# A three-block decoder layer on eight cores: query weights in one load, all keys first, the context turned by diagonals

## The chip, the cores and the metric

The kernel runs on all 8 cores of one Trainium2 chip. Each core computes 64 of the 512 output rows and no core talks to another. The metric is the device time of the slowest core in microseconds (us).

## The reference, cut to what matters

```python
def reference(x, ctx_4096, ...):             # x (2, 256, 512), ctx (2, 512, 512), f32
    x = layernorm(x + self_attn(x))          # 32 heads of 16, causal; q, k, v, o: 512x512 with bias
    x = layernorm(x + cross_attn(x, ctx))    # one head of 512; Q and K rmsnormed, values = rmsnorm(ctx) * fn_w
    x = layernorm(x + ffn(x))                # int8-like: per-row scales, gate/up 512 -> 256, silu, down 256 -> 512
    return x
```

For the self attention, scores are (q k) / 4, later keys are masked, and a softmax follows. The cross attention scales every context row by 1 / sqrt(mean square) first, projects it to keys, norms these again, and multiplies the softmax by the normed context rows.

## The kernel before, in words

A core holds one batch's 256 rows of x in transposed form (features on partitions) and owns 64 query rows. Everything is one hand-written order for each engine; semaphores in the dictionary `done` (and `loaded` for transfers) are the only coupling. Nothing is scheduled by a planner.

- **Loads.** SP issues transfers in the order `first` (blocks 0 and 2), `small`, three `rest` blocks, `wv`, `ctx`, `xwk`, `rows`, `wo`, `xwq`, and the weights of the last block. ACT issues `first` blocks 1 and 3. A `first` block k holds x's k-th 128 features, and the columns of key and query weights for the first 128 outputs; `rest` block c holds the c-th 128 outputs of both.
- **Self attention.** For each of 4 output chunks c TensorE (PE) forms keys (256 columns, `key_product`, L207) and queries (64 columns, `query_product`, L211), ACT copies the keys out, DVE spreads the queries over heads (`spread_queries`, L610), PE forms the scores of two quads of four heads (`scores`, L238), DVE masks them and takes the maximum (`mask_scores`, L619), ACT takes the exponentials (`exps`, L500). Then the values (`values`, L245). `turn_probs` (L262) transposes the probabilities, `turn` copies them out (ACT the even quads, DVE the odd ones, L627), `mix` (L275) multiplies them by the values, `select_heads` (L637 to L640) picks each head's part and divides by the softmax sum, `project_out` (L314) applies wo.
- **Context.** ACT squares the four tiles of context rows (L545) and forms the 1 / rms, DVE scales the rows by it (L689), PE transposes them (`turn_context`, L286), ACT and DVE split the result in a high and a low f32r part (`context_high`, `context_low`, L631), and `cross_keys` (L306) forms the keys in three passes of four products each for every chunk f. POOL forms the low part of the weights (L807), and multiplies the context rows by fn_w (L813), and the weights of the last block by their scales.
- **Rest.** Additions of x + bias and of a bias of the queries are products with an identity (L385, L390) accumulated in PSUM; the residual of the second block is a product with a diagonal matrix of the softmax sums (L439). Three layernorms use `statistics` and `cross_stats`, since a row lies on two partitions. `keep_busy` (L203) issues products of zeros while PE waits.

## Time and profile before

| what | us |
|---|---|
| median of 3 runs | 95.22 (94.82 to 95.4) |
| the profiled execution | 95.86 |
| its span, slowest core (core 5) | 94.1 |
| spans of the 8 cores | 90.1 to 94.1 |
| PE busy | 79.2 |
| VectorE (DVE) busy | 42.6 |
| ScalarE (ACT) busy | 30.5 |
| GpSimd (POOL) busy | 21.4 |

Lines L... are lines of the kernel before. A row of a timeline gives start, duration, engine, line, operation, what is written from what, the shapes and how many instructions it stands for; in brackets is the idle time of the engine before it and what ended it. An f32 product is recorded as two matmul instructions, a transpose as one. PEclk is the granted TensorE clock in tenths, one digit for each 2.35 us.

### The profile page before, as it was taken

The numbers are of one execution on the slowest core, as the hardware profiler recorded it, in microseconds if no ns is written. First come the engines' busy times: TensorE is split into PE (matmuls) and PEld (weight loads), VectorE is DVE, ScalarE is ACT, GpSimd is POOL, SyncE is SP. The second block draws the span as 40 slices with busy tenths as digits, with TensorE's granted clock in tenths as the row PEclk, the third lists the DMA queues.
The fourth block names the chain that finished last, engine by engine and source line by source line (L and its number), as shares of the span: only waits on it lengthen the run. The fifth ranks groups of instructions, "written<-read, shape, count | busy, mean of one in ns | idle before, by whom it ended". The sixth has DMA issues, their size and how long they took to land.

```text
span 94.1 us, 1325 instructions; the slowest of 8 cores (90.1 to 94.1 us)
## 1 busy us (share of the span) xinstructions
PE 79.2 (84%) x490; PEld 55.3 (59%) x490; DVE 42.6 (45%) x125; ACT 30.5 (32%) x86; POOL 21.4 (23%) x30
## 2 busy tenths in 40 slices
PE   6939899999999905999997999999969997695740
PEld 4538677787444605597674648667637676383430
DVE  0000204372456199749976832633123038867140
ACT  2200203854749991526040201303453020241020
POOL 6400000000000099708999950000000000000000
PEclk9996558999999995559999999999999999999998
DMA  1999999999999998960000000000000000000001
GB/s 34 196 272 305 303 307 320 348 348 320 342 341 316 143 278 169 260 152 0 0 0 0 7 0 0 0 0 0 7 0 0 0 0 0 0 7 0 0 0 56
DMA packets 3030, 11.36 MB, mean 121 GB/s; under 512 B 336, under 2 KB 848, under 8 KB 2256
## 3 DMA queue, kind: packets, MB, share of 16 engines
q1 hardware_dynamic: 2736, 10.75, 39.0%
q10 hardware_dynamic: 288, 0.52, 2.4%
q8 instruction: 4, 0.07, 0.3%
q14 instruction: 2, 0.02, 0.0%
HBM read 11.15 MB, written 0.13 MB: 120 GB/s over the span
## 4 chain that ended last, share of the span: by engine, by line
PE 60%; DVE 13%; ACT 10%; DMA 9%; issue 4%; SPq 1%; DVEq 0%
PE bank L306 11%; PE bank L314 10%; DMA rest_sb<-rest 9%; PE bank L207 8%; PE bank L203 4%; DVE fn_sb L689 4%; PE bank L238 4%; PE bank L286 3%; PE bank L275 3%; PE bank L211 3%; ACT junk_sb L545 3%; PE bank L262 2%; PE bank L458 2%; ACT probs_sb L500 2%; PE bank L245 2%
## 5 line engine op out<-in xcount | busy, mean ns | idle before, releaser
L306 PE MATMUL bank<-fn_hl_sb,xwk_hl_sb 128*128 128x512 f32 x48 | 12.9, 407 | 0.0
L203 PE MATMUL bank<-zeros_sb 128*128 128x256 bf16 x81 | 11.9, 304 | 0.9 <-DVE zeros_sb L660 0.9
L807 POOL TENSOR_TENSOR xwk_hl_sb<-xwk_sb,xwk_hl_sb 128x512 fp32r<-128x512 f32 x4 | 5.5, 1402 | 29.5 <-ACT xwk_hl_sb L491 29.5
L203 PEld LDWEIGHTS bank<-zeros_sb 128*128 128x128 bf16 x81 | 8.6, 112 | 3.2 <-DVE zeros_sb L660 0.9
L306 PEld LDWEIGHTS bank<-fn_hl_sb,xwk_hl_sb 128*128 128x128 f32 x48 | 8.5, 188 | 2.4 <-issue 0.9
L619 DVE CUSTOM_DVE_ANT_0 probs_sb<-bank,small_sb 128x128 f32<-128x128 f32 (+1 forms) x16 | 4.8, 354 | 10.3 <-PE bank L238 10.3
L500 ACT ACTIVATE probs_sb<-probs_sb,neg_max_sb 128x128 f32<-128x128 f32 (+1 forms) x16 | 7.1, 443 | 5.1 <-DVE neg_max_sb L619 5.1
L207 PE MATMUL bank<-first_sb,rest_sb 128*128 128x256 f32 x24 | 7.7, 475 | 0.4 <-DMA rest_sb<-rest 0.4
L245 PE MATMUL bank<-wv_sb,first_sb 128*128 128x512 f32 x16 | 7.4, 602 | 0.0
L207 PEld LDWEIGHTS bank<-first_sb,rest_sb 128*128 128x128 f32 x24 | 5.4, 238 | 1.4 <-DMA rest_sb<-rest 0.6
L286 PE MATMUL bank<-ident_sb,fn_sb 128*128 128x128 f32 x16 | 3.4, 388 | 3.3 <-DVE fn_sb L689 3.3
L813 POOL TENSOR_TENSOR fn_sb<-fn_sb,fnw_rows_sb 128x512 f32<-128x512 f32 x4 | 5.1, 1304 | 3.4 <-PE bank L286 3.4
L491 ACT ACTIVATE k_t_sb<-bank,small_sb 128x256 f32<-128x256 f32 x4 | 1.9, 474 | 11.7 <-PE bank L207 11.7
L521 ACT ACTIVATE rest_sb<-bank,small_sb 128x512 f32<-128x512 f32 x4 | 2.8, 688 | 8.7 <-PE bank L306 8.2
L817 POOL TENSOR_TENSOR gu_sb<-gu_sb,s_gu_rows_sb 128x512 f32<-128x512 f32 x4 | 5.0, 1291 | 0.0
L286 PEld LDWEIGHTS bank<-ident_sb,fn_sb 128*128 128x128 f32 x16 | 3.0, 213 | 3.4 <-issue 3.4
L275 PE MATMUL bank<-probs_t_sb,v_sb 128*64 128x256 f32 (+1 forms) x32 | 4.2, 387 | 1.0 <-DVE probs_t_sb L627 1.0
L207 PE MATMUL bank<-first_sb 128*128 128x256 f32 x8 | 3.6, 543 | 1.5 <-DMA first_sb<-first 1.5
L487 ACT ACTIVATE st_sb<-st_sb 128x1 f32<-128x1 f32 x3 | 0.9, 294 | 12.3 <-DVE st_sb L656 12.3
L689 DVE TENSOR_SCALAR fn_sb<-fn_sb,ctx_rms_sb 128x512 f32<-128x512 f32 x4 | 3.7, 985 | 2.5 <-ACT ctx_rms_sb L488 2.5
L245 PEld LDWEIGHTS bank<-wv_sb,first_sb 128*128 128x128 f32 x16 | 2.9, 190 | 3.2 <-issue 3.2
L647 DVE TENSOR_SCALAR first_sb<-bank,small_sb,qkw_sb 128x512 f32<-128x512 f32 x4 | 3.2, 811 | 2.4 <-PE bank L306 1.6
(151 smaller groups left out, 125.1 us busy)
## 6 DMA issues: line engine op xcount, KB each, us to landing
rest_sb<-rest SPq DMA_DIRECT2D x3, 512.0 KB, 9.4
wv_sb<-wv SPq DMA_DIRECT2D x1, 1024.0 KB, 13.2
fn_sb<-ctx_rows SPq DMA_DIRECT2D x1, 1024.0 KB, 15.0
xwk_sb<-xwk SPq DMA_DIRECT2D x1, 1024.0 KB, 18.0
wo_sb<-wo SPq DMA_DIRECT2D x1, 1024.0 KB, 21.2
xwq_sb<-xwq SPq DMA_DIRECT2D x1, 1024.0 KB, 24.1
gu_sb<-w_gate_up SPq DMA_DIRECT2D x1, 1024.0 KB, 29.0
rows_sb<-rows SPq DMA_DIRECT2D x1, 704.0 KB, 19.7
```

The lines of the kernel that those rows point to most:

```text
L203: pe.matmul(dst[:, 0:2 * P], zeros[:].to_broadcast([P, P]), zeros[:].to_broadcast([P, 2 * P]), start=True, stop=True)
L207: return pe.matmul(k_bank[c % 2][:, 0:L], w_keys(k, c), x_t(k), start=(k == 0), stop=(k == KC - 1))
L245: ins = pe.matmul(v_bank[t][:], x_t(k)[:, t * P:(t + 1) * P], wv[:, k], start=(k == 0), stop=(k == KC - 1))
L275: ins = pe.matmul(sums, v[:, k, n * QROWS:(n + 1) * QROWS], probs_t[:, n % 4, k * 2 * P:(k + 2) * P if k == 0 else 3 * P], start=(k == 0), ...
L286: ins = pe.transpose(x_bank[d % 2][:, block(s)], fn[:, s, block(d)], ident[:])
L306: ins = pe.matmul(x_bank[f % 2][:], xwk_hl[:, s, k, block(f)], fn_hl[:, m, k], start=(i == 0), stop=(i == len(steps) - 1))
L314: ins = pe.matmul(dst[side(g), 0:F2], stationary, moving[:, half(g)], start=first_one, stop=last_one)
L500: ins = act.activation(probs[:, n, place], probs[:, n, place], ACT.Exp, scale=-1.0, bias=neg_max[:, n, kt:kt + 1], accum_out=den[:, n, kt: ...
L689: dve.tensor_scalar(fn[:, s], fn[:, s], ctx_rms[:, s:s + 1], None, ALU.mult).then_inc(done["fn"], 1)
L807: pool.tensor_tensor(xwk_hl[:, 1, k], xwk[:, k], f32(xwk_hl[:, 0, k]), ALU.subtract).then_inc(done["xwk_lo"], 1)
L813: pool.tensor_tensor(fn[:, s], fn[:, s], fnw_rows[:], ALU.mult).then_inc(done["fn_w"], 1)
L817: pool.tensor_tensor(gu[:, k], gu[:, k], s_gu_rows[:], ALU.mult).then_inc(done["gu_scaled"], 1)
```

## The change

- **Queries.** The query weights are one 1 MB tile `wq`, loaded after all key weights. The own 64 rows are the stationary operand and the result has rows on partitions (`q_bank`); DVE copies it out (`q_rows`) and PE transposes two blocks (`turn_queries`) from which `spread_queries` reads. The own rows lie side by side in the middle of x (`x_own`), so the order of the keys is another and the mask has three blocks of its own.
- **Keys.** A `first` block holds x and the key weights of two chunks; `rest` is one transfer of the other two. All four `first` blocks are issued by SP. All keys stand in four banks before the queries. The start's products of zeros are 32 instead of 17.
- **Values** are formed between the scores of the chunks.
- **Context.** It stays unscaled in `ctx_rows`. ACT squares it between the exponentials. POOL forms four diagonal matrices of 1 / rms (`diag`), and `turn_context` multiplies rows by diagonal (a plain f32 product). ACT scales the rows for the values later (`normalise_context`).
- **Identity products.** L385, L390 and L439 are gone: DVE adds x + bias to the projection, the bias in the copy of the queries, and the residual with the softmax sum (`z`), which comes as a 257th column of ones in `fn`. The squares of the keys are summed by DVE for three chunks, so that two of four `key_norms` remain.
- **Order.** Some `cross_keys` parts move, 10 instead of 14 zero products stand in the softmax, 8 instead of 4 ahead of the second statistics; the last block's `unscale` product comes after the transpose of `qi`.

```diff
-        first, rest = sb("first", [KC, L + 2 * P]), sb("rest", [KC - 1, 2, KC, P])
+        first, rest = sb("first", [KC, L + F2]), sb("rest", [KC, F2])
...
-            load("first0", first[:, 0], a["first"][0])
-            load("first2", first[:, 2], a["first"][2])
+            for k in range(KC):
+                load(f"first{k}", first[:, k], a["first"][k])
             load("small", small[:], a["small"])
-            for c in range(1, KC):
-                load(f"rest{c}", rest[:, c - 1].rearrange("p w k f -> p (w k f)"), a["rest"][c - 1])
+            load("rest", rest[:], a["rest"])
+            load("wq", wq[:], a["wq"])
             load("wv", wv[:], a["wv"])
-            load("ctx", fn[:], a["ctx_rows"])
+            load("ctx", ctx_rows[:], a["ctx_rows"])
...
+            def turn_queries():
+                for b in range(BLOCKS):
+                    pe.wait_ge(done["q_rows"], BLOCKS if b else 1)
+                    pe.transpose(qt_bank[b][:, 0:P], q_rows[:, block(b)], ident[:]).then_inc(done["q_turned"], 1)
...
             def turn_context(d):
                 if d == 0:
-                    pe.wait_ge(done["masked"], QUADS)
-                    pe.wait_ge(done["fn"], ST)
+                    pe.wait_ge(done["diag"], ST)
+                    pe.wait_ge(done["v_dve"], 1)
+                if d == 1:
+                    pe.wait_ge(done["v_act"], 1)
                 if d >= 2:
                     pe.wait_ge(done["fn_lo"], d - 1)
                 for s in range(ST):
-                    ins = pe.transpose(x_bank[d % 2][:, block(s)], fn[:, s, block(d)], ident[:])
+                    ins = pe.matmul(x_bank[d % 2][:, block(s)], ctx_rows[:, s, block(d)], diag[:, s], start=True, stop=True)
...
             turn_probs(0)
             turn_probs(1)
-            spread_rden()
             turn_context(0)
             turn_context(1)
-            pe.wait_ge(done["v_dve"], 1)
-            pe.wait_ge(done["v_act"], 1)
+            spread_rden()
             mix(0)
...
-            pe.matmul(o_bank[:, 0:F2], ident[:], xbo[:], start=True, stop=False)
             pe.wait_ge(loaded["wo"], 16)
-            project_out(0)
-            project_out(1)
-            project_out(2)
-            pe.matmul(xq_bank[:, 0:F2], ident[:], rows[:, ROW_XBQ:ROW_XBQ + F2], start=True, stop=False)
-            project_out(3)
-            cross_keys(2, 0, 4)
+            for c in range(KC):
+                project_out(c)
+            cross_keys(2, 0, 8)
             cross_stats(1, norm_bank)
-            cross_keys(2, 4, 12)
+            cross_keys(2, 8, 12)
+            cross_keys(3, 0, 4)
...
-                    ins = by_half(av_bank, prob_t[:, b, h], fn[:, 2 * h + b], (b, h) == (0, 0), False)
-            pe.wait_ge(done["own_den"], 1)
-            pe.matmul(av_bank[:, 0:F2], own_den[:], x2[:], start=False, stop=True).then_inc(done["av_summed"], 1)
-            keep_busy(4, xqt_bank[1])
+                    for g in range(2):
+                        ins = pe.matmul(av_bank[side(g), 0:F2 + 1], prob_t[:, b, h], fn[:, 2 * h + b, g],
+                                        start=(b, h) == (0, 0), stop=(b, h) == (1, 1))
+            ins.then_inc(done["av_summed"], 1)
+            keep_busy(8, busy_bank)
...
+            pe.wait_ge(done["qi"], 1)
+            pe.transpose(qit_bank[:].bitcast(BF16)[:, 0:P], qi[:], ident_b[:]).then_inc(done["qi_turned"], 1)
             pe.wait_ge(done["x3"], 1)
             pe.wait_ge(done["unscale"], 1)
             pe.matmul(down_bank[:, 0:F2], unscale[:], x3[:], start=True, stop=False)
-            pe.wait_ge(done["qi"], 1)
...
+            def square_sum(f):
+                if f > 1:
+                    dve.wait_ge(done["k_acc"], f - 1)
+                dve.tensor_tensor(k_sq[:, 0], k_sq[:, 0], k_sq[:, f], ALU.add).then_inc(done["k_acc"], 1)
...
-            statistics(2, av_bank[:, 0:F2], norm_bank)
-            own(normalise(x3b[:], av_bank[:, 0:F2]))
+            own(dve.scalar_tensor_tensor(z[:], x2[:], av_bank[:, F2:F2 + 1], av_bank[:, 0:F2], ALU.mult, ALU.add))
+            dve.bn_stats(bn, z[:]).then_inc(done["stats"], 1)
...
+            pool.wait_ge(done["rms"], 1)
+            for s in range(ST):
+                pool.tensor_scalar(diag[:, s], ident[:], ctx_rms[:, s:s + 1], None, ALU.mult).then_inc(done["diag"], 1)
             for k in range(KC):
                 pool.wait_ge(done["xwk_hi"], k + 1)
...
```

PE at the start, from the last `first` product on (the banks are PSUM, `first_sb` holds x). Before:

```order
L211 MATMUL bank<-first_sb 128x64
L207 MATMUL bank<-first_sb,rest_sb 128x256 x4
L238 MATMUL bank<-k_t_sb,q_heads_sb 128x128 x2
L238 MATMUL bank<-k_t_sb,q_heads_sb 128x256 x2
L211 MATMUL bank<-first_sb,rest_sb 128x64 x4
```

Now, from the first real product on:

```order
L210 MATMUL bank<-first_sb 128x256 x8
L210 MATMUL bank<-first_sb,rest_sb 128x256 x8
L310 MATMUL bank<-wq_sb,first_sb 64x256 x8
L238 MATMUL bank<-wv_sb,first_sb 128x512
L220 MATMUL bank<-ident_sb,q_rows_sb 128x128 x2
L238 MATMUL bank<-wv_sb,first_sb 128x512
L231 MATMUL bank<-k_t_sb,q_heads_sb 128x128 x2
L231 MATMUL bank<-k_t_sb,q_heads_sb 128x256 x2
```

The first scores (L238 before, L231 now) stood after 8 key products and one chunk's queries; now they stand after all 16 key products, all queries, and half of the first block of values, so behind the transfers of `wq` and `wv`.

ACT from the last exponentials to the copy of the values. Before:

```order
L500 ACTIVATE probs_sb,den_sb<-probs_sb,neg_max_sb 128x256
L545 ACTIVATE junk_sb,ctx_ss_sb<-fn_sb 128x512 x4
L487 ACTIVATE ctx_log_sb<-ctx_ss_sb,st_sb 128x4
L488 ACTIVATE ctx_rms_sb<-ctx_log_sb 128x4
L491 ACTIVATE xwk_hl_sb<-xwk_sb 128x512 x2
L491 ACTIVATE v_sb<-bank 128x512
```

Now, from the fourth square (L512) on:

```order
L512 ACTIVATE junk_sb,ctx_ss_sb<-ctx_rows_sb 128x512
L481 ACTIVATE ctx_log_sb<-ctx_ss_sb,st_sb 128x4
L482 ACTIVATE ctx_rms_sb<-ctx_log_sb 128x4
L494 ACTIVATE probs_sb,den_sb<-probs_sb,neg_max_sb 128x128
L494 ACTIVATE probs_sb,den_sb<-probs_sb,neg_max_sb 128x256
L485 ACTIVATE xwk_hl_sb<-xwk_sb 128x512
L494 ACTIVATE probs_sb,den_sb<-probs_sb,neg_max_sb 128x128
L494 ACTIVATE probs_sb,den_sb<-probs_sb,neg_max_sb 128x256
L485 ACTIVATE xwk_hl_sb<-xwk_sb 128x512
L494 ACTIVATE probs_sb,den_sb<-probs_sb,neg_max_sb 128x128
L494 ACTIVATE probs_sb,den_sb<-probs_sb,neg_max_sb 128x256
L485 ACTIVATE v_sb<-bank 128x512
```

The squares and the 1 / rms stood after all eight quads' exponentials; they now stand ahead of the last three, and the same 8 exponentials, 4 squares, 2 weight copies and the copy of v are still one sequence on ACT, with the copy of v last.

## Rows read from the trace of the kernel before

**Rows 1.** Spans of two cores and their mean granted clock.
```profile
core 0: 90.1 us, clock 0.977
core 5: 94.1 us, clock 0.923
```

**Rows 2.** The page, core 5, 40 slices: granted clock in tenths, GB/s moved.
```profile
PEclk9996558999999995559999999999999999999998
GB/s 34 196 272 305 303 307 320 348 348 320 342 341 316 143 278 169 260 152 0 0 0 0 7 0 0 0 0 0 7 0 0 0 0 0 0 7 0 0 0 56
```

**Rows 3.** Timeline of core 5, PE, up to the context: start, duration, what, [idle before].
```profile
0.93 3.73 PE L203 MATMUL bank<-zeros_sb 128*128 128x256 bf16 x17 [0.93 <-DVE zeros_sb L660]
...
6.17 0.70 PE L207 MATMUL bank<-first_sb 128*128 128x256 f32 x2 [1.51 <-DMA first_sb<-first]
...
10.77 3.78 PE L207 MATMUL bank<-first_sb,rest_sb 128*128 128x256 f32 x8 [0.38 <-DMA rest_sb<-rest]
...
20.04 1.95 PE L207 MATMUL bank<-first_sb,rest_sb 128*128 128x256 f32 x8
...
22.77 1.10 PE L211 MATMUL bank<-first_sb,rest_sb 128*128 128x64 f32 x8
...
25.57 0.93 PE L238 MATMUL bank<-k_t_sb,q_heads_sb 64*128 64x128 f32 x8
...
32.43 0.69 PE L253 MATMUL bank<-spread_sb,small_sb 128*64 128x64 f32 x16
...
36.39 1.94 PE L286 MATMUL bank<-ident_sb,fn_sb 128*128 128x128 f32 x8 [3.27 <-DVE fn_sb L689]
```

**Rows 4.** Core 0's timeline, PE: the first context turns and the second mix.
```profile
33.49 1.06 PE L286 MATMUL bank<-ident_sb,fn_sb 128*128 128x128 f32 x8 [3.27 <-DVE fn_sb L689]
...
38.58 0.87 PE L275 MATMUL bank<-probs_t_sb,v_sb 128*64 128x256 f32 x8
```

**Rows 5.** Core 5's timeline, PE: the second mix.
```profile
42.50 0.87 PE L275 MATMUL bank<-probs_t_sb,v_sb 128*64 128x256 f32 x8
```

**Rows 6.** The load of wv: SP's issue (timeline), and issue to landing (page).
```profile
4.20 0.67 SPq L175 DMA_DIRECT2D wv_sb<-wv  x1
...
wv_sb<-wv SPq DMA_DIRECT2D x1, 1024.0 KB, 13.2
```

**Rows 7.** ACT in the chain of core 5 (start, duration, what).
```profile
27.21 1.86 ACT probs_sb L500 x8
...
30.47 0.73 ACT junk_sb L545 x2
```

**Rows 8.** Timeline of core 5: ACT's weight copies, DVE's and POOL's nearest operations.
```profile
3.18 0.45 POOL L804 TENSOR_TENSOR both_sb<-dup_sb 128x128 f32<-128x128 f32 x1
...
29.39 0.69 DVE L684 TENSOR_TENSOR spread_sb<-small_sb,rden_sb 128x512 f32<-128x512 f32 x1
...
32.42 1.13 ACT L491 ACTIVATE xwk_hl_sb<-xwk_sb 128x512 fp32r<-128x512 f32 x2
...
36.63 1.21 DVE L692 TENSOR_TENSOR own_rden_sb<-bank,small_sb 128x1024 f32<-128x1024 f32 x1
```

**Rows 9.** The page: POOL's low part of the weights (busy us, mean ns).
```profile
L807 POOL TENSOR_TENSOR xwk_hl_sb<-xwk_sb,xwk_hl_sb 128x512 fp32r<-128x512 f32 x4 | 5.5, 1402 | 29.5 <-ACT xwk_hl_sb L491 29.5
```

**Rows 10.** The chain of core 5 from the projection to the end.
```profile
53.49 0.43 PE bank L385 x2
...
55.37 0.63 PE bank L390 x2
...
65.29 2.31 PE bank L314 x20
...
70.47 1.59 PE bank L203 x14
...
74.58 0.64 PE bank L439 x2
...
86.98 0.67 PE bank L466 x2
```

More of the change, by code:

```diff
@@ L112, in decoder_core @@
         rstd, ln_log = col(), col()
-        q_ss, rho_log, rho, top, nm, xden, eps_den = (col() for _ in range(7))
+        q_ss, rho_log, rho, top, nm, eps_den = (col() for _ in range(6))
         am, am_clip, sc, iv = (col(2) for _ in range(4))
@@ L234, in scores @@
                     pe.wait_ge(done["masked"], 2 * c - 2)
-                for kt, place, keys_of in places:
+                for kt, place in places:
                     for q in range(2):
@@ L494, in keys @@
                 act.wait_ge(done["k_summed"], c + 1)
-                copy(k_t[:, c], k_bank[c % 2][:, 0:L], bias=column(BK + c)).then_inc(done["k"], 1)
+                copy(k_t[:, c], k_bank[c][:, 0:L], bias=column(BK + c)).then_inc(done["k"], 1)
             def exps(n):
                 act.wait_ge(done["masked"], n + 1)
-                for kt, place, _ in places:
+                for kt, place in places:
                     ins = act.activation(probs[:, n, place], probs[:, n, place], ACT.Exp, scale=-1.0,
@@ L515, in context_high, with context_squares, normalise_context @@
                 copy(fn_hl[:, 0, d], x_bank[d % 2][:], scale=column(FNW + d)).then_inc(done["fn_hi"], 1)
+            def context_squares(s):
+                own(act.activation(junk[:], ctx_rows[:, s], ACT.Square, accum_out=ctx_ss[:, s:s + 1]))
+            def normalise_context(s):
+                copy(fn[:, s, :, 0:F2], ctx_rows[:, s].rearrange("p (g f) -> p g f", g=2), scale=ctx_rms[:, s:s + 1])\
+                    .then_inc(done["fn"], 1)
             def key_squares(f):
@@ L616, in mask_scores @@
                 dve.wait_ge(done["scored"], n + 1)
-                for kt, place, mask in places:
-                    m = slice(MASK + mask.start, MASK + mask.stop)
+                for kt, place in places:
+                    m = slice(MASK + place.start, MASK + place.stop)
                     ins = dve.tensor_tensor_reduce(probs[:, n, place], s_bank[n % 4][:, place], small[:, m], scale=-1.0,
@@ L666, in _ @@
             dve.tensor_tensor(qkw[:], small[:, QNW:QNW + KC], small[:, KNW:KNW + KC], ALU.mult).then_inc(done["qkw"], 1)
+            dve.wait_ge(done["q_summed"], 1)
+            for b in range(BLOCKS):
+                dve.tensor_copy(q_rows[:, block(b)], q_bank[:, block(b)]).then_inc(done["q_rows"], 1)
             spread_queries(0)
@@ L686, in _ @@
                .then_inc(done["rden"], 1)
-            dve.wait_ge(done["rms"], 1)
-            for s in range(ST):
-                dve.tensor_scalar(fn[:, s], fn[:, s], ctx_rms[:, s:s + 1], None, ALU.mult).then_inc(done["fn"], 1)
             turn(1)
@@ L860 @@
                                 L0_xattn_qn_w, L0_xattn_kn_w, L0_xattn_fn_w)], axis=1)
-    wk, wq = columns(L0_attn_Wk), columns(L0_attn_Wq)
+    wk = columns(L0_attn_Wk)
     shared = {
-        "rest": np.stack([np.concatenate([w[:, :, c * P:(c + 1) * P].reshape(P, D) for w in (wk, wq)], axis=1) for c in range(1, KC)]),
+        "rest": wk[:, :, F2:], "wq": columns(L0_attn_Wq),
         "wv": columns(L0_attn_Wv), "wo": columns(L0_attn_Wo), "xwq": columns(L0_xattn_Wq_w), "xwk": columns(L0_xattn_Wk_w),
@@ L868 @@
     }
-    own = [(n // PER_BATCH, key_order(n % PER_BATCH).reshape(KT, PER_BATCH, HALF)[:, 0].ravel()) for n in range(CORES)]
+    own = [(n // PER_BATCH, key_order(n % PER_BATCH)[P - HALF:P + HALF]) for n in range(CORES)]
     in_maps = []
@@ L874 @@
         maps = shared | {
[L875 removed]
+            "first": np.concatenate([x_cols, wk[:, :, 0:F2]], axis=2).transpose(1, 0, 2),
             "small": np.concatenate([features, constants(n % PER_BATCH)], axis=1).astype(np.float32),
```

214 lines of the change are left out of this document (108 added, 106 removed).

## The prediction

> **What bounds the kernel now.** First the spans: the slowest core takes 94.1 us, the fastest 90.1, at a lower mean clock on the slow one [rows 1]. Then the granted clock by slices: it is near 10 tenths except in slices 4 to 7 and 16 to 17 [rows 2], so core 5 ran at half clock (1.2 instead of 2.4 GHz) at some 7 to 15 us and again at 35 to 41 us. The PE timeline says what stood ahead of each fall: at the start PE sat idle 1.51 us until `first` landed, and 8 instructions of key products then took 3.78 us where they later take 1.95; before the context was turned PE sat idle 3.27 us for DVE's scaling of the rows, and eight transposes then took 1.94 us [rows 3]. Core 0 ran its eight in 1.06 us after the same idle time, and ended its second `mix` at 38.58 + 0.87 = 39.5 us [rows 4], core 5 at 43.4 us [rows 5]. From there both cores need 50.6 to 50.7 us to their ends. So the span is set by how late attention gets to the second `mix`, and by a remainder in which PE and chains of small operations alternate. I make the sum in these two parts, on core 5, the slowest.
>
> **Part 1, up to the end of the second `mix`.** *Start.* The 17 zero products took 3.73 us; 15 more at 1.59 / 14 = 0.11 us [rows 10] keep PE busy from 0.9 to 6.4 us. The first block was there at 6.2 us, so the idle time of 1.51 us goes. The 16 instructions of key products of two chunks at 1.95 / 8 = 0.24 us end at about 10.2 us; PE then waits for `rest`, which lands where the first `rest` block landed (10.8 us [rows 3]) plus 0.2 us for the 64 KB by which `small` grew (at 305 GB/s [rows 2]); the other 16 end at 14.9 us. All queries are 16 half-width instructions at 2.31 / 20 = 0.12 us [rows 10]: 16.8 us.
>
> Now comes a new wait: the next product wants `wv`. It is issued at 4.2 us and lands 13.2 us later, at 17.4 us [rows 6]; the bytes ahead of it are the same but for those 64 KB, so 17.6 us. Before, the first scores stood ahead of the other chunks' weights; now everything of attention stands behind `wv`. One value product (2 instructions of 512 columns, as four of 256: 0.9 us), two transposes at 1.06 / 8 = 0.13 us [rows 4], another value product: the first scores start at 19.8 us. ACT started on a block's exponentials 27.21 - 25.57 = 1.6 us after its scores started [rows 3, 7]: 21.4 us.
>
> *ACT then is the bound.* Its sequence up to the copy of v is unbroken: 8 quads at 1.86 / 2 = 0.93 us, 4 squares at 0.75 us [rows 7], 0.5 us for 1 / rms, and 3 copies of 128x512 at 1.13 / 2 = 0.57 us [rows 8]. That is 7.4 + 3.0 + 0.5 + 1.7 = 12.6 us, and v is ready at 34.0 us. PE's own work in this stretch (six more value products of 0.9 us and four blocks of scores of 0.93 us) ends near 29 us and is hidden. DVE's scaling of the rows (3.3 us of waiting [rows 3]) is gone from the path; in its place POOL forms four diagonals once 1 / rms is there, at 21.4 + 5 x 0.93 + 3.0 + 0.5 = 29.6 us. The trace has no such operation: the bounds are 0.45 us (a 128x128 sum on POOL [rows 8]) and 1.4 us (a 128x512 one [rows 9]); I take 0.45, the row of the same size: 31.4 us. Until 33 us this is hidden, since the second turn wants v.
>
> *The turns* are now f32 products: 8 instructions instead of 4 transposes. The nearest row is the 64-column f32 product, 1.10 / 8 = 0.14 us each [rows 3]: 1.1 us a turn instead of 0.53 [rows 4]. A page of the Trainium skill (TensorE: Matmul & The Clock Gate, Terms) says that the transpose mode is four times faster for f32. The rows agree in the direction, not in the size: a transpose is one instruction of 0.13 us, a product two of 0.14. By the page a turn would be 2.1 us; what this makes is a rival below.
>
> So: second turn 34.0 to 35.1 us; `spread_rden`, which now stands behind it, 0.7 us [rows 3]; DVE's `own_rden` 1.2 us, two low parts at 0.75 us (the 0.69 us row [rows 8] and a little more), during which the third turn starts (37.8 us); the fourth ends at 40.0 us and `mix` at 40.9 us. Against 43.4 us that is **-2.5 us** at full clock.
>
> *The clock.* PE would be idle from 29.7 to 31.4 us and from 32.5 to 34.0 us, 3.2 us in all, as much as the 3.27 us after which core 5 fell to half clock. I expect the fall again. At half clock the second turn costs 1.1 us more, and about as much again falls on `spread_rden`, the later turns or `mix`: **+2.2 us**. The ends are 0 (no fall) and 4.5 us (all three turns, spread and `mix` at double price).
>
> **Part 2, the remainder.** The identity products L385 and L390 leave a stretch in which PE is never idle: -0.43 - 0.63 = -1.06 us [rows 10]. Of the 20 instructions between the query transposes and the norm of the queries [rows 10] 12 go: 8 for good, 4 to an earlier place, net 8 x 0.12 = 0.9 us; half of it I give back to ACT and DVE, which are next to be waited for: -0.45. What DVE gets for it is hidden: the first sum of squares (0.69 us [rows 8], up to 1.2 us beside POOL) ends before the first statistics, as PE now has 8 instructions of `cross_keys` (2 us) there. ACT's four scalings for the values (0.6 us each, as its copies) lie where it waits for PE. Sum **-1.5 us**.
>
> The end: 4 zero products fewer in the softmax, whose 14 were what the transposes waited for, -0.46 us [rows 10]; the product L439 goes, -0.64 us, and a DVE operation over 256 columns comes, from 0.35 (half of 0.69 us [rows 8]) to 0.6 us, net -0.2; the normalisation reads SBUF, -0.1; the `unscale` product (0.67 us [rows 10]) goes beside the copy of `qi`, of which 0.35 us are gained. Sum **-1.1 us**.
>
> **Total** -2.5 + 2.2 - 1.5 - 1.1 = -2.9 us. The profiled execution took 95.86 us with a span of 94.1; it would be 93.0. It is 0.6 us above the median, so against 95.22 us I say **92.3 us**, and 91.3 to 93.6 for this case. A change of 1% (0.95 us) is about what a measurement tells.
>
> **Rivals.** (B) *The clock holds in the middle*, since a turn stands between the two idle times and the fall is short. For it: core 0's eight transposes still ran at full clock right after their 3.27 us [rows 4]. Against: core 5's did not [rows 3], and the slowest core sets the time. Without the 2.2 us: 90.1 us. Chance 0.16.
>
> (C) *A new stall on the way to the turns.* Either a diagonal costs 1.4 us, so that the four are ready at 35.2 us, the first turn ends at 36.3 instead of 32.5 and the second starts 2.3 us later; or PE falls to half clock in the wait for `wv` (0.8 us, against the 1.51 us that brought the first fall) and the 3 us up to the first scores' end nearly double. Either gives about 94.7 us. Chance 0.15.
>
> (D) *Slower: the single queue.* Everything now hangs on `wv`, 3.94 MB down SP's queue with no help from ACT's. If that queue moved only the 196 GB/s of slice 2, `wv` would land at 2.35 + 20.1 = 22.5 us, 4.9 us later, which goes through to the end: 97.2 us. It makes the kernel slower by 1% from 3.9 us on. Against it: all later slices moved 305 GB/s and more from SP's queue alone [rows 2]. The Trainium skill (DMA: Bandwidth & Descriptors, Issuing engines are not separate DMA queues) states that transfers run on the same 16 engines whoever issues them; those slices agree. Chance 0.10.
>
> (E) *A diagonal product costs four transposes*: 4 x 4 x 0.13 = 2.1 us a turn, 1.0 us more for each of the three turns on the path: 95.3 us. Against: the 0.14 us row. This is what the page's factor of four would make. Chance 0.05.
>
> The forecast has the rest, 0.54. Faster by over 1% (under 94.27 us): 0.54 + 0.16 and a quarter of C, 0.74. Within 1%: the rest of C, and E, 0.16. Slower: D, 0.10. The range for 8 times in 10 goes from B's to E's time: 90.1 to 95.3 us.
>
> **What would show it.** Start: no idle PE before 6.4 us, high clock to 15 us on all cores, and spans of the cores closer together. A wait of PE for `wv` at 17 to 18 us. First exponential at 21 to 22 us, then ACT unbroken to the copy of v at 34 us, and the second turn waiting for ACT. Diagonals at 0.45 us. A turn of 8 instructions in 1.1 us. The second `mix` ended at 41 to 43 us. No idle PE between projection and query transposes. The prediction is wrong if ACT isn't what the second turn waits for, if `wv` lands past 19 us, or if the remainder after the second `mix` shortens by less than 1.5 us or by more than 4.

## The result, and the profile after

The changed kernel takes **97.09 us** (median of 4 runs, 96.64 to 97.34) against 95.31 us for the kernel before in the same set (94.82 to 95.76): a ratio of 1.019, 95% interval 1.010 to 1.027. It is slower, by 1 to 2.7%, where 92.3 us was forecast, and past the range's upper end of 95.3. The profiled execution took 97.34 us with a span of 95.5. Here and below, ratios leave out executions in which one die was over 1% longer at a lower clock, medians and counts take all.

The cores of that execution (span and mean granted clock), which answer to [rows 1]:

```profile
core 0: 94.5 us, clock 0.828
...
core 5: 95.5 us, clock 0.816
core 6: 94.3 us, clock 0.829
```

Before, the cores lay between 90.1 and 94.1 us with clocks of 0.92 to 0.98. Now all eight lie within 1.2 us of each other, and all have nearly the same low clock (0.816 to 0.835). The page's line of the granted clock for core 5, which answers to [rows 2], and the same core by stretches (columns: stretch, length, PE busy with its instructions, granted clock, DMA share, GB/s):

```profile
PEclk9999988888888875788888888888888888888885
```
```profile
0.00:10.00 10.00, 9.02 (x48) 1.00 0.82 208
11.00:36.00 25.00, 22.82 (x100) 0.81 0.97 305
38.00:94.00 56.00, 51.28 (x327) 0.80 0.07 17
```

The clock is full for the first five slices (of 2.4 us), and from about 11 us to the end it is 0.81 of it (the records hold 0.8125): neither of the two levels that the prediction reckoned with, but a third one, and no stretch of waiting stands ahead of it. Only slices 15 to 17 (33 to 41 us) hold a piece of half clock, where the prediction expected it.

Core 5's PE timeline (start, duration, what, [idle before]), beside [rows 3]:

```profile
0.91 5.56 PE L206 MATMUL bank<-zeros_sb 128*128 128x256 bf16 x32 [0.91 <-DVE zeros_sb L674]
6.31 3.62 PE L210 MATMUL bank<-first_sb 128*128 128x256 f32 x16
10.21 4.35 PE L210 MATMUL bank<-first_sb,rest_sb 128*128 128x256 f32 x16 [0.29 <-DMA rest_sb<-rest]
14.49 2.33 PE L310 MATMUL bank<-wq_sb,first_sb 128*64 128x256 f32 x16
17.49 1.34 PE L238 MATMUL bank<-wv_sb,first_sb 128*128 128x512 f32 x2 [0.67 <-DMA wv_sb<-wv]
...
20.08 1.09 PE L231 MATMUL bank<-k_t_sb,q_heads_sb 64*128 64x128 f32 x8
...
33.27 1.36 PE L282 MATMUL bank<-diag_sb,ctx_rows_sb 128*128 128x128 f32 x8 [1.16 <-POOL diag_sb L827]
34.97 1.80 PE L282 MATMUL bank<-diag_sb,ctx_rows_sb 128*128 128x128 f32 x8 [0.34 <-ACT v_sb L485]
...
42.29 1.02 PE L268 MATMUL bank<-probs_t_sb,v_sb 128*64 128x256 f32 x8
```

The start is as forecast: 32 zero products, no wait for `first`, keys ending at 14.6 us (14.9 forecast), `wv` at 17.5 (17.6), first scores at 20.1 (19.8). But the second set of 16 key instructions takes 4.35 us where the first took 3.62, and from there everything on PE is a fifth longer. The second `mix` ends at 43.3 us, no earlier than before (43.4 us [rows 5]), and the remainder takes 52.2 us instead of 50.7: against two of the prediction's signs (`mix` ended at 41 to 43 us, a remainder shorter by at least 1.5 us). Two lines of the page, the landing of `wv` beside [rows 6] (last column: us from issue to landing) and the diagonals (busy us, mean ns), show nothing out of order:

```profile
L827 POOL TENSOR_SCALAR diag_sb<-ident_sb,ctx_rms_sb 128x128 f32<-128x128 f32 x4 | 2.3, 604 | 27.2 <-ACT ctx_rms_sb L482 27.2
...
wv_sb<-wv SPq DMA_DIRECT2D x1, 1024.0 KB, 13.5
```

### The profile page after: what moved, and what is told of

Read it like the earlier page. It is cut to its first block, busy times and chain, and to the rows that moved or that the text cites. A ratio compares the mean times of both kernels' runs of the same rounds, so it can differ in the third digit from the quotient of the medians.

```text
span 95.5 us, 1342 instructions; the slowest of 8 cores (94.3 to 95.5 us)
## 1 busy us (share of the span) xinstructions
PE 85.9 (90%) x495; PEld 57.2 (60%) x495; DVE 40.3 (42%) x125; ACT 32.3 (34%) x89; POOL 23.4 (25%) x35
## 4 chain that ended last, share of the span: by engine, by line
PE 66%; DMA 14%; ACT 8%; DVE 4%; SPq 3%; issue 2%; DVEq 0%; ACTq 0%
DMA wv_sb<-wv 14%; PE bank L302 14%; PE bank L310 10%; PE bank L206 8%; PE bank L238 7%; PE bank L282 4%; PE bank L268 4%; ACT probs_sb L494 4%; PE bank L231 3%; SPq L178 3%; PE bank L255 3%; PE bank L430 2%; PE bank L451 2%; PE bank L332 2%; PE bank L246 1%
## 5 line engine op out<-in xcount | busy, mean ns | idle before, releaser
L206 PE MATMUL bank<-zeros_sb 128*128 128x256 bf16 x100 | 15.6, 321 | 0.9 <-DVE zeros_sb L674 0.9
L302 PE MATMUL bank<-fn_hl_sb,xwk_hl_sb 128*128 128x512 f32 x48 | 14.5, 449 | 0.0
L206 PEld LDWEIGHTS bank<-zeros_sb 128*128 128x128 bf16 x100 | 11.1, 118 | 4.5 <-issue 1.1
L238 PE MATMUL bank<-wv_sb,first_sb 128*128 128x512 f32 x16 | 9.7, 727 | 0.7 <-DMA wv_sb<-wv 0.7
L827 POOL TENSOR_SCALAR diag_sb<-ident_sb,ctx_rms_sb 128x128 f32<-128x128 f32 x4 | 2.3, 604 | 27.2 <-ACT ctx_rms_sb L482 27.2
L282 PE MATMUL bank<-diag_sb,ctx_rows_sb 128*128 128x128 f32 x32 | 5.6, 337 | 1.5 <-POOL diag_sb L827 1.2
L282 PEld LDWEIGHTS bank<-diag_sb,ctx_rows_sb 128*128 128x128 f32 x32 | 4.9, 237 | 2.2 <-POOL diag_sb L827 1.4
L238 PEld LDWEIGHTS bank<-wv_sb,first_sb 128*128 128x128 f32 x16 | 3.0, 219 | 4.2 <-issue 3.0
L231 PEld LDWEIGHTS bank<-k_t_sb,q_heads_sb 64*128 64x128 f32 x32 | 2.5, 216 | 3.7 <-issue 3.7
L210 PE MATMUL bank<-first_sb,rest_sb 128*128 128x256 f32 x16 | 4.3, 433 | 0.3 <-DMA rest_sb<-rest 0.3
L522 ACT ACTIVATE k_sq_sb<-bank,small_sb 128x512 f32<-128x512 f32 x4 | 2.7, 686 | 5.2 <-PE bank L302 5.2
L231 PE MATMUL bank<-k_t_sb,q_heads_sb 64*128 64x128 f32 (+1 forms) x32 | 4.3, 398 | 0.0
```

Of the source, the lines that this page charges most:

```text
L206: pe.matmul(dst[:, 0:2 * P], zeros[:].to_broadcast([P, P]), zeros[:].to_broadcast([P, 2 * P]), start=True, stop=True)
L231: ins = pe.matmul(s_bank[(2 * c + q) % 4][:, place], q_heads[r, c, kt].rearrange("p e i -> p (e i)"), k_t[r, c, 0:(P, L)[kt]], start=True, ...
L238: ins = pe.matmul(v_bank[t][:], x_t(k)[:, t * P:(t + 1) * P], wv[:, k], start=(k == 0), stop=(k == KC - 1))
L282: ins = pe.matmul(x_bank[d % 2][:, block(s)], ctx_rows[:, s, block(d)], diag[:, s], start=True, stop=True)
L302: ins = pe.matmul(x_bank[f % 2][:], xwk_hl[:, s, k, block(f)], fn_hl[:, m, k], start=(i == 0), stop=(i == len(steps) - 1))
```

## Experiments

Two theories stood at the start, and the rest grew from them. **A: the zero products.** 32 instead of 17 of them, run into the real work without a gap on all eight cores, bring the 0.81 clock. **B: the key products.** Before, a wait, the narrow query products and scores stood between them [rows 3]; now 32 full-width f32 instructions follow one another at full clock, and that brings it. Rivals to both: the structure of the change is slower anyway, or the chip is to blame.

The clock falls on pairs of cores (0 and 1, 2 and 3, 4 and 5, 6 and 7), so the measure below is how many pairs, over all executions of a kernel, are low: both cores with a mean granted clock under 0.88. In the traces such a core runs at 0.81 from about 11 us, some from about 16 us, to the end. A spell of 0.81 that ends again leaves the mean above 0.88 and is not counted; where a trace shows one, the text says so. "None" stands where too few executions were left for a ratio.

| kernel (name of its expectation) | chip | median us | ratio to before | pairs low |
|---|---|---|---|---|
| the change | first set | 97.09 | 1.019 (1.010 to 1.027) | 16 of 16 |
| the change (after_again) | 4 | 97.50 | 1.015 (1.009 to 1.021) | 28 of 40 |
| the change (after_3) | 6 | 97.42 | 1.016 (1.005 to 1.028) | 15 of 24 |
| the change (after_4) | 5 | 96.94 | none | 14 of 20 |
| the change (after_5) | 2 | 97.45 | 1.019 (1.015 to 1.024) | 22 of 28 |
| 24 zero products (a24) | 4 | 97.67 | none | 6 of 12 |
| 17 zero products (a17) | 0 | 93.84 | 0.976 (0.962 to 0.989) | 0 of 16 |
| 17 zero products (a17_b) | 6 | 97.01 | 1.021 (1.003 to 1.039) | 10 of 32 |
| 2 zero products (a2) | 0 | 93.62 | 0.978 (0.966 to 0.991) | 0 of 8 |
| 2 zero products (a2_b) | 5 | 92.68 | none | 0 of 16 |
| 32, half the keys broken up (a_dilute) | 0 | 93.87 | 0.981 (0.968 to 0.994) | 0 of 8 |
| 32, all keys broken up (a32_dil) | 5 | 92.71 | none | 0 of 16 |
| **32, all keys broken up (a32_dil_again)** | 2 | **92.64** | **0.970 (0.966 to 0.974)** | 0 of 32 |
| 17, all keys broken up (a17_dil) | 5 | 92.74 | none | 0 of 16 |
| 17, keys wait for all blocks (a17_wait) | 4 | 94.92 | 0.978 (0.966 to 0.991) | 0 of 8 |
| 17, ACT turns the context earlier (a17_early) | 4 | 99.07 | none | 4 of 24 |
| 32, a gap behind the keys (a32_gap) | 6 | 104.81 | 1.093 (1.077 to 1.109) | 12 of 16 |
| before, 32 zero products (b32) | 0 | 97.65 | 1.014 (0.993 to 1.036) | 0 of 20 |
| before, 32 zero products (b32_b) | 6 | 96.07 | 0.996 (0.987 to 1.005) | 0 of 40 |

The kernel before, run beside them on the five numbered chips: 2 of 224 pairs, both in one execution of 105.85 us of which no trace was kept.

### First set: fewer zero products, more zero products before, keys broken up (chip 0)

17 instead of 32 ahead of the keys:

```
-START_BUSY, SOFTMAX_BUSY, ... = 32, 10, 22, 6, 14
+START_BUSY, SOFTMAX_BUSY, ... = 17, 10, 22, 6, 14
```

> The changed kernel with 17 instead of 32 zero products at the start, as before. All eight cores of the changed kernel were granted 0.81 from about 11 us to the end. Theory A (the 32 zero products bring all cores to the key products at the same moment and at full clock, and that draws the clock down): the granted clock is back at 0.93 to 0.98 and the time falls to 92 to 94 us. Theory B (the 16 instructions of 256-column key products in a row on all cores do it, whatever stands ahead): the clock stays at 0.81 to 0.84 and the time is 96.5 to 98.5 us, the same or a little more than the changed kernel's 97.1. Theory C (something later than the start, as the real products with diagonals): clock falls after 30 us only.

The kernel before with the change's number:

```
-START_BUSY, SOFTMAX_BUSY, ... = 17, 14, 22, 6, 14, 10
+START_BUSY, SOFTMAX_BUSY, ... = 32, 14, 22, 6, 14, 10
```

> The kernel before with 32 instead of 17 zero products at the start. Theory A: all cores are granted 0.81 from 10 to 15 us on and the time is 97 to 100 us (23% more on PE's share of the path). Theory B: the clock holds (narrow query products stand between the key products), the idle time of 1.5 us at the start is gone with the half-clock stretch after it, and the time falls to 92 to 94 us.

Two of them:

```
+START_BUSY, SOFTMAX_BUSY, ... = 2, 10, 22, 6, 14
```

> The changed kernel with 2 zero products at the start: PE is idle for up to 5 us and enters the key products at half clock. Theory A: no fall to 0.81 at all; half clock until some 10 to 13 us; 92 to 94.5 us. Theory B: the fall to 0.81 comes later, when dense products at full clock have run for some us; 96 to 98 us.

32 ahead, and two zero products after each of the first eight key products (of two instructions each):

```
                 for c in range(2):
                     ins = key_product(c, k)
                     ...
+                    keep_busy(2, busy_bank)
```

> The changed kernel with two zero products after each of the first 8 key products, so that only about two thirds of PE's time up to 11 us is real data; PE reaches the third chunk's keys some 1 us later. Theory B (density of real products on all cores): the fall comes later or not at all; if it does not come, 92.5 to 94.5 us. Theory A: nothing changes, 97 to 98 us with 0.81 to 0.84.

All three versions of the change took 93.6 to 93.9 us, 2% under the kernel before, and no pair stayed low. So without a lasting fall the change is faster. The kernel before with 32 was 1.4% slower with an interval on both sides of 1, without a pair that stayed low. But the third level did come on this chip, in every one of the four traces, and was given back. The clock line of core 4 of the kernel with half the keys broken up, a stretch of its core 0, and a stretch of core 2 of the kernel before with 32 (columns as above):

```profile
PEclk9999999888999996699999999999999999999995
```
```profile
17.00:31.00 14.00, 14.00 (x54) 0.81 1.00 334
```
```profile
30.00:44.00 14.00, 10.68 (x78) 0.81 0.81 181
```

With half the keys broken up all eight cores fell to 0.81 at 15 to 17 us and stayed there for 6 to 15 us. So breaking up half the keys put the fall off and did not prevent it. The kernel before with 32 did so on all eight cores at 29 to 30 us, for 4 to 15 us, where the trace of the kernel before with its own 17, from the first measurement, shows no such stretch. In the version with 17 zero products cores 6 and 7 had the level from about 16 to 20 us, in the one with 2 cores 4 to 7 did. So this set proves neither theory: on chip 0 nothing lasted, whatever the kernel, and the control was missing there. The pairs counted on it say little of the cause.

### Second set: the control, and where 17 stands (chip 4)

> The changed kernel itself, unchanged, timed beside the others of this set. If its fall to 0.81 up to the end belongs to the kernel (Theory A with B: 32 zero products and then dense key products on all cores), it is seen again in nearly every run, at 96.5 to 97.5 us. If it belonged to the chip or the hour of the first measurement (rival R), the clock is 0.93 to 0.98 and the time 93 to 94.5 us.

The unchanged kernel, on another chip, gave this (core, span, clock):

```profile
core 1: 94.9 us, clock 0.835
core 2: 91.6 us, clock 0.963
core 3: 88.9 us, clock 1.000
core 4: 95.3 us, clock 0.832
```

One kernel, one execution: a core at full clock nearly to the end takes 88.9 us, the four at 0.83 (cores 0, 1, 4 and 5) take 94.7 to 95.3, two of them (0 and 1) on its own die. The third level costs **some 6 us of span**, and where it falls, the slowest core has it. Since one pair is enough to set the time, 28 of 40 pairs put all 10 executions at 97.06 us or above.

24 zero products:

```
+START_BUSY, SOFTMAX_BUSY, ... = 24, 10, 22, 6, 14
```

> 24 zero products at the start, between 17 (93.8 us) and 32 (97.1 us). PE is then busy to about 5.5 us. If the common start at full clock counts, the early cores (first block at 4.5 us) now wait for no transfer and the late ones for 0.7 us: a fall to 0.81 on some cores or for a part of the time, 94 to 96 us. If it is a matter of the chip (R): 93.5 us, as with 17.

6 of 12 pairs, so the third level is still there with 24, and the time is that of 32, not the 94 to 96 us expected. With 17 and a wait for all of `first` ahead of the keys:

```
             keep_busy(START_BUSY, busy_bank)
+            pe.wait_ge(loaded[f"first{KC - 1}"], 16)
```

> 17 zero products, but the first key product waits until all four first blocks have landed (about 7 us), so that all cores start their 8 key products (16 instructions) late and without a stall in them, after 2.5 us of idle time. If a common dense start suffices (theory B'), the clock falls to 0.81 and holds: 96 to 98 us. If PE must have been busy before it (theory A', the zero products count as load), there is none or a short fall, half clock at 8 to 14 us in its place, and 93.5 to 95.5 us.

PE stood idle 4.5 us on core 5 and ran the first 16 key instructions at half speed (6.23 us, against 3.62 for the next 16), and no pair stayed low in 8: 94.9 us, 1.1 us above 17 zero products without the wait, on another chip. The second half of the keys and the queries behind it ran unbroken at full clock.

The fourth asks another question, whether ACT's order can bring the turns forward:

```
             turn_context(1)
-            spread_rden()
             mix(0)
             turn_probs(2)
             turn_probs(3)
+            spread_rden()
 ...
```

On ACT the copy of v and `turn(0)` move ahead of the last two quads' exponentials, on DVE `turn(1)` ahead of the wait for all exponentials; it has 17 zero products.

> 17 zero products, and ACT copies v and turns the first probabilities ahead of the last two quads' exponentials, DVE turns its first ones before it waits for them, PE mixes the first chunk before the sums are spread. Theory (ACT's unbroken sequence up to the copy of v holds the second context turn): the second turn starts 2 to 3 us earlier, right behind the first; 92 to 93 us against 93.8. Rival (DVE's own_rden and the exponentials of the last quads set the second mix anyway): 93.5 to 94.5 us.

It wins nothing. On core 0 (clock 0.981) the two first turns follow one another (31.78 us, 2.05 for both), but the third and fourth wait:

```profile
35.37 0.69 PE L246 MATMUL bank<-spread_sb,small_sb 128*64 128x64 f32 x16
38.16 2.05 PE L282 MATMUL bank<-diag_sb,ctx_rows_sb 128*128 128x128 f32 x16 [2.11 <-DVE fn_hl_sb L636]
40.15 0.87 PE L268 MATMUL bank<-probs_t_sb,v_sb 128*64 128x256 f32 x8
```

The second `mix` ends at 41.0 us, where the unchanged order ends it at 40.5 on a core at full clock: what ACT no longer delays, DVE does. Four low pairs of 24 set its median of 99.07 us; the two executions without one took 95.60 and 97.14 us.

### Third set: zero products alone, and does the level last (chip 6)

> The changed kernel again, as the control of this set, since chips differ in how readily the clock falls. Expected as twice before: in every run at least one pair of cores at 0.81 to 0.84 from 11 us to the end, the others at 0.96 to 1.0 with spans of 89 to 91.5 us; 97 to 98 us in all.

> The changed kernel with 17 zero products, on the same chip as its control. If the 15 extra zero products are what makes the fall (theory A'), no more than one run in five has a pair of cores at 0.81 to the end, and the fast runs are at 93.3 to 94.5 us, 3 to 4% under the control. If the first result was the chip's (R), half of the pairs fall as in the control and the median is over 96 us.

> The kernel before with 32 zero products, on the same chip. If zero products alone make the lasting fall, pairs at 0.81 to 0.84 to the end and 98 us or more. If they need the dense key products behind them (theory A' with B), short spells of 0.81 at most, mean clocks above 0.9 and 96 to 98 us, no faster than the kernel before.

17 zero products, which had looked like the cure, bring the fall on this chip in 10 of 32 pairs. One execution of it (span and clock of some cores); cores 4 and 5 fell at about 16 us, behind the key products:

```profile
core 3: 89.5 us, clock 0.981
core 4: 94.6 us, clock 0.843
core 5: 95.0 us, clock 0.836
```

The kernel before with 32 zero products has not one in 40, against 15 of 24 of the control, and its time is that of the kernel before. Zero products alone don't bring the lasting fall; **A falls** as the whole cause. What is left of it is that ahead of unbroken keys they add to the odds: with 2 of them 0 of 24 pairs, with 17 10 of 48 (14 of 72 with the reordered version), with 24 6 of 12, with 32 95 of 128, over all chips.

Does the level last because the load does, or once it has come? PE was made to stand idle ahead of the queries:

```
+            pe.wait_ge(loaded["ctx"], 16)
             pe.wait_ge(loaded["wq"], 16)
             for k in range(KC):
                 ins = by_half(q_bank, x_own(k), wq[:, k], ...)
```

> The changed kernel with 32 zero products, and PE waits for the context rows before the queries: it is idle from 14.5 to some 20 us, and everything of attention is 3 us later. If the load at the moment holds the clock at 0.81 (theory L), it is released in the gap, the rest runs at 0.93 to 1.0 and the time is 95.5 to 97.5 us although 3 us were added. If the fall once made lasts whatever PE does (theory S), the pairs stay at 0.81 to the end and the time is 99.5 to 101.5 us.

12 of 16 pairs low, 104.81 us, above the time of either theory: the queries start at 20.7 us instead of 14.5, 6 us later where 3 were reckoned, and at half clock. Its core 3 by stretches (columns as above):

```profile
11.00:16.00 5.00, 4.49 (x16) 0.81 1.03 324
16.00:20.70 4.70, 0.00 (x0) 0.71 0.98 333
20.70:24.40 3.70, 3.61 (x17) 0.50 0.99 325
26.50:40.00 13.50, 13.11 (x53) 0.81 1.00 269
40.00:43.00 3.00, 1.86 (x11) 0.81 0.61 77
43.00:46.00 3.00, 3.00 (x29) 0.50 0.00 1
52.00:100.00 48.00, 44.80 (x283) 0.81 0.00 1
```

After 4.7 us without an instruction the clock goes to its half, as after other waits, and comes back from there to 0.81, not to 1.00, and does so again after the second fall, up to the end. So a gap behind the fall cures nothing. That a fall can end by itself, under load, the traces of chip 0 show; what decides between the two is open.

### Fourth and fifth set: the key products broken up, with the control beside it (chips 5 and 2)

One zero product after each key product of a block, in both halves of the keys; the 32 ahead stay:

```
             def keys(c):
                 for k in range(KC):
                     ins = key_product(c, k)
+                    if k < KC - 1:
+                        keep_busy(1, busy_bank)
                 ins.then_inc(done["k_summed"], 1)
+                keep_busy(1, busy_bank)
 ...
             for k in range(KC):
                 ...
                     ins = key_product(c, k)
                     ...
+                    keep_busy(1, busy_bank)
```

> Control of this set: the changed kernel. On three chips so far 16 of 16, 28 of 40 and 15 of 24 pairs of cores (counted over executions) stood at 0.81 to 0.84 to the end. Expected again: more than half of the pairs, 97 to 98 us.

> 32 zero products as in the changed kernel, and one zero product after each of the 16 key products, which costs little as PE waits for rest and for wv there. Theory B (the unbroken real key products on all cores bring the fall; the zero products ahead only add to the odds): under a quarter of the pairs fall, the pairs at full clock are at 89 to 92 us, fast runs at 93.5 to 95 us. Rival A (32 zero products and PE never idle are enough): as many pairs fall as in the control, 97 to 98 us.

> 2 zero products, so that the first key products run at half clock. Theory B with the clock's part in it: they draw less at half clock; fewer pairs fall than with 17 (10 of 32): none to one in ten, 93.5 to 95 us. Rival R (only chips differ): as many as with 17 or more, 96 to 97.5 us.

> 17 zero products and one after each key product. Theory B: no lasting fall in any pair, 93.3 to 94.8 us, and at least 2% under the kernel before. Rival: 96 to 97.5 us as a17_b.

The control had 14 of 20 pairs low; the three others, 48 pairs in all, none, and none of their traces has a stretch of over 1 us at 0.81. Their times lie within 0.1 us of each other, 0.6 to 0.8 us under the least that was expected. One of the three has its keys unbroken, with 2 zero products ahead. Its first 16 key instructions ran at half speed (core 0, the next 16 below it):

```profile
3.97 5.40 PE L210 MATMUL bank<-first_sb 128*128 128x256 f32 x16 [2.45 <-DMA first_sb<-first]
10.61 3.72 PE L210 MATMUL bank<-first_sb,rest_sb 128*128 128x256 f32 x16 [1.24 <-DMA rest_sb<-rest]
```

On its eight cores they took 5.3 to 6.7 us against 3.62, yet the time is as good, as PE waits for `rest` and `wv` behind them anyway. The last two runs repeat the control and the version with all keys broken up, with more executions, on one chip:

> The change itself again, as the control of the next run on whatever chip this is. Every theory: 96.5 to 98 us, more than half of the pairs of cores at 0.81 of the clock from about 11 us to the end (14 of 16, 28 of 40, 15 of 24 and 14 of 20 so far). If under a quarter of the pairs fall here, the next run tells nothing of the cause.

> The change with one zero product after each of its 16 key products, 32 zero products ahead kept, in five rounds. Theory B (the unbroken real key products bring the 0.81 clock, the zero products ahead only add to its odds): no pair of cores at 0.81 to the end, 92.4 to 93.6 us, ratio to the kernel before 0.96 to 0.975. Theory A (the 32 zero products bring it): as the control, 96.5 us or more, half of the pairs low. Theory chance (the set before was lucky by its chip): some pairs low, 93 to 97 us by execution.

22 of 28 pairs against 0 of 32; 97.45 us against 92.64. The clock line of the slowest core of the version with all keys broken up (core 2, span 90.7 us), and below it that core's PE timeline:

```profile
PEclk9999999999999995799999999999999999999995
```
```profile
0.91 6.59 PE L206 MATMUL bank<-zeros_sb 128*128 128x256 bf16 x32 [0.91 <-DVE zeros_sb L678]
7.34 0.59 PE L210 MATMUL bank<-first_sb 128*128 128x256 f32 x2
7.78 0.27 PE L206 MATMUL bank<-zeros_sb 128*128 128x256 bf16 x1
...
16.13 1.95 PE L313 MATMUL bank<-wq_sb,first_sb 128*64 128x256 f32 x16
18.00 1.13 PE L241 MATMUL bank<-wv_sb,first_sb 128*128 128x512 f32 x2
...
32.55 1.16 PE L285 MATMUL bank<-diag_sb,ctx_rows_sb 128*128 128x128 f32 x8 [2.31 <-POOL diag_sb L831]
34.26 2.07 PE L285 MATMUL bank<-diag_sb,ctx_rows_sb 128*128 128x128 f32 x8 [0.54 <-ACT v_sb L489]
36.26 1.12 PE L249 MATMUL bank<-spread_sb,small_sb 128*64 128x64 f32 x16
```

Full clock through keys, queries, values and scores. It costs little: the values start at 18.0 us, 0.7 us later than on a core of the unchanged version at full clock, and don't wait for `wv` any more; cores that kept the full clock (0.999 or 1.000) took 88.5 to 89.7 us, against 88.6 to 88.9 in the control. This version **beats both kernels**: 0.970 of the kernel before (0.966 to 0.974).

What is shown of the cause is that the lasting fall needs both halves of the new start. With the unbroken key products taken away, by zero products between them and everything else in place, it is gone, on two chips with the control beside it (0 of 48 pairs against 36 of 48). With the busy start ahead of them taken away, 2 zero products instead of 32, it is gone too (0 of 16 against 14 of 20, chip 5). B can hold both: the zero products ahead decide how many key products run at full speed (the first 16 instructions took 3.62 us with 32, 4.47 with 17 on core 4 of a17_b, 5.3 to 6.7 with 2), and that may be their whole part. This is argued, no run separates the two. Unbroken real products of mixed width don't bring the fall: in the broken-up version above queries, values and scores follow one another without a zero product and without idle time from 16.1 to 30.2 us, at full clock.

Open is what the fall goes by, the load of a stretch or its unbroken length at full clock, since the zero products change both; why a pair falls and its neighbour doesn't in the same execution; why some pairs fell only at 16 us; and why chip 0 gave the clock back.

## Why the prediction was wrong, by its steps

**The step that failed is "The clock".** It put +2.2 us for one more fall to the half clock in the middle, with ends of 0 and 4.5 us, and counted on "high clock to 15 us on all cores". A third level was no term of the sum and no rival, so it stood at nothing. The trace showed a fifth less clock from about 11 us to the end on all cores, some 6 us on each. It can be read off one execution: core 3 of after_again at full clock, 88.9 us; cores at 0.83, 94.7 to 95.3 us. Core 5 of the result, at 95.5, lost 6.6 us against core 3: 2.8 by the end of the second `mix` (43.3 against 40.5), 3.8 behind it. The forecast span was 94.1 - 2.9 = 91.2; with 6 us in place of the 2.2, the same sum gives 95.0, and 95.5 was measured. The half clock in the middle came as well on cores 1 and 5 (94.9 and 95.5 us), and added little: cores 2 and 4 without it took 94.5 and 95.0.

The forecast's sum had room for two levels only, and its rivals took them from the one core that had shown the half clock. What the trace before could have said: the change strings together on eight cores the full-width products that the old order kept apart by narrow ones, scores and waits [rows 3], and no stretch of before shows what clock that gets.

The Trainium skill (TensorE: Matmul & The Clock Gate, Part 1) states a rule on just this: a peak-current limiter takes a die to 13/16 of the clock once three of its cores run dense matmuls, and zeroed inputs don't trip it. The prediction cites the same page for another rule and passed over this one. The level agrees (0.8125 in the records), and so does it that zero products ahead of the old order brought no lasting fall (0 of 60 pairs). Three things the runs show otherwise: the fall came by pairs of cores and not by die (0.831, 0.835, 0.963 and 1.000 on one die of after_again), it outlasted 4.7 us without an instruction (a32_gap, chip 6), and on chip 0 it ended under load (PE was busy all of the 14.00 us that core 0 of a_dilute stood at 0.81). The rule taken alone, for a kernel with all eight cores busy, would have put the kernel before at that level too, and only 2 of its 224 pairs were low.

**The rest, read where the clock was full.** Core 3 of after_again is the prediction's own case (PE timeline):

```profile
5.75 3.62 PE L210 MATMUL bank<-first_sb 128*128 128x256 f32 x16
10.62 3.72 PE L210 MATMUL bank<-first_sb,rest_sb 128*128 128x256 f32 x16 [1.25 <-DMA rest_sb<-rest]
...
17.30 1.13 PE L238 MATMUL bank<-wv_sb,first_sb 128*128 128x512 f32 x2 [1.08 <-DMA wv_sb<-wv]
...
19.43 0.93 PE L231 MATMUL bank<-k_t_sb,q_heads_sb 64*128 64x128 f32 x8
...
31.85 1.16 PE L282 MATMUL bank<-diag_sb,ctx_rows_sb 128*128 128x128 f32 x8 [2.31 <-POOL diag_sb L827]
33.54 1.16 PE L282 MATMUL bank<-diag_sb,ctx_rows_sb 128*128 128x128 f32 x8 [0.54 <-ACT v_sb L485]
34.86 0.69 PE L246 MATMUL bank<-spread_sb,small_sb 128*64 128x64 f32 x16 [0.15 <-DVE spread_sb L701]
...
37.66 2.05 PE L282 MATMUL bank<-diag_sb,ctx_rows_sb 128*128 128x128 f32 x16 [0.56 <-DVE fn_hl_sb L636]
39.64 0.87 PE L268 MATMUL bank<-probs_t_sb,v_sb 128*64 128x256 f32 x8
```

- *Start.* Keys end at 14.3 us (14.9 forecast), `wv` is waited for until 17.3 (17.6), first scores at 19.4 (19.8). Right.
- *ACT then is the bound.* Right: the second turn waits for the copy of v and starts at 33.5 us (34.0).
- *Diagonals.* 2.35 us for four (POOL, L827), 0.60 us each where the lower bound of 0.45 was taken; they were there at 31.8 us (31.4), and hidden.
- *The turns.* 1.16 us for 8 instructions (1.1 forecast); rival E did not come. The factor of four that the Trainium skill states for the transpose mode (TensorE: Matmul & The Clock Gate, Terms) is 2.2 here, 1.16 against the 0.53 us of four transposes.
- *DVE's spread, own_rden and lows.* The second `mix` ends at 40.5 us (40.9): -2.9 us against core 5 before, where -2.5 stood. But core 5 had run at half clock twice on its way [rows 2]. Core 0 before, at a mean of 0.977, ended the same `mix` at 39.5 us [rows 4], 1.0 us ahead of core 3 here. So this gain is the price of a half clock that went, not of a shorter path.
- *The clock in the middle.* The expected fall came on some cores, also core 5 of the result. Core 2 of the broken-up version runs its second turn in 2.07 us instead of 1.16, `spread_rden` in 1.12 instead of 0.69, `mix` in 1.06 instead of 0.87, together +1.5 us where 2.2 was taken. Core 3 had none after the same waits (2.31 and 0.54 us), which is rival B's case. This is not where the miss lies.
- *Part 2.* On core 3, from the second `mix` to the end, 48.4 us (88.9 - 40.5) against 50.6 to 50.7 before: -2.3 us, forecast -1.5 and -1.1. For the 0.3 us that lack, a wait that the prediction didn't have is the likeliest place; no run took it away:

```profile
57.01 0.33 PE L393 MATMUL bank<-ident_sb,x_sb 128*128 128x128 f32 x1 [0.89 <-DVE x_sb L656]
```

The second half of the residual x waits for DVE between the two transposes, 0.89 us on this core; core 5 of the result, at the low clock, has no such wait.

The sum at full clock, 94.1 - 2.5 - 1.5 - 1.1 = 89.0 us, stands against a measured 88.9. That it meets so well is in part luck: part 1 gained 0.4 us more and part 2 0.3 us less than forecast, and the 94.1 us that it starts from, core 5's, held two half-clock spells. Like against like, cores that kept the full clock took 88.9 us (median of 20, the change) against 90.7 (42, the kernel before, five chips): the new order itself is worth 1.8 us. With the half clock in the middle on the slowest core the versions in which no pair stays low take 92.6 to 92.7 us on chips 2 and 5, against 92.3 forecast. Rivals C and D did not happen: the diagonals were hidden, `wv` landed as forecast. The prediction's ground against D was read a little high: two of the later slices moved less than 305 GB/s, 272 and 303 [rows 2], which cost nothing here. The case on the slower side that the prediction did have, D, is not the one that came, and the chance of 0.10 for all slower cases rested on that one mechanism.

## What to carry to other kernels

Moving the densest products of all cores to one unbroken stretch behind a busy start can change the clock that they are granted, so read the granted clock as a number and look for a third level beside full and half; one pair of cores that falls sets the time of the whole. Run the unchanged kernel beside every experiment: on chip 0, the one without such a control, the fall lasted in no version, which told nothing of the edits. When a reordering that should gain 3% loses 2% with its other steps in place, compare a core at full clock with one below it in the same execution before doubting the steps. Here a zero product behind each real one in that stretch kept the clock, for 0.2 us of span at full clock (median 89.1 against 88.9 us); 2 zero products ahead instead of 32 did it as well on the one chip where they had a control.

## What was not expected of the hardware

- A granted clock of 0.8125, on pairs of cores, from 10 to 11 us (some pairs from 16) and held to the end: 95 of 128 pairs of the changed kernel were low, and 2 of 224 of the one before. On chip 0 the same level came for 4 to 15 us and went, on all eight cores of two versions.
- It cost 6 us of 89, 7%, not the 23% that the clock alone would make: products that follow one another are a fifth longer (query products 2.33 us for 16 instead of 1.95), but the waits for DMA, ACT and DVE take up a part of it. PE's wait for the diagonals is 1.16 us at the low clock, and 2.31 at the full one.
- A diagonal of 128x128 by POOL, identity times a column, took 0.60 us, above the 0.45 us of a sum of the same size [rows 8].
- DVE's spread of 1 / den took 1.47 us beside POOL's products (L701, core 3 of after_again), where it took 0.69 before [rows 8], still off the path but for 0.15 us.
